# Column sums of a symmetrised matrix: added by VectorE at the end of each row step instead of by GpSimd

## The chip, the cores and the metric

One NeuronCore of one Trainium2 chip runs the kernel. Its engines have a queue each and run at the same time: TensorE (PE in the profile; PEld is its weight load), VectorE (DVE), ScalarE (ACT), GpSimd (POOL) and SyncE (SP), whose queue issues all the DMAs here. The metric is the device time of one execution in microseconds (us); a time quoted without more is the median of several runs.

## The reference, cut to what matters

```
A    = (adj + adj.T) / 2 + I                 # 2048 x 2048, fp32
deg  = A.sum(axis=1)
dinv = where(deg > 0, deg ** -0.5, 0)
N    = dinv[:, None] * A * dinv[None, :]
y    = (adj @ N) @ x
out  = layernorm(x + y)                      # rows of 512, eps 1e-5
```

The kernel computes adj @ (N @ x): with W = adj + adj.T + 2I it forms z = dinv/2 * (W @ (dinv * x)), and then adj @ z, the residual and the layernorm. So the first stage needs W (each row block plus the transposed column block), the degrees of all rows, and the product of W with u = dinv * x. Every fp32 operand is split into a high and a low part, and a product of two tiles is three matmul passes (high by high, high by low, low by high).

## The kernel before, in words

The matrix is a grid of 16 by 16 tiles of 128 by 128 (`NB` = 16); `NR` = 12 and `G` = 4, so tile columns 12 to 15 form the "lot" of a row and tile columns up to 11 lie in `store`. The first stage walks over the rows k = 0 to 15, one step each. Only the upper triangle is built; the rest is mirrored from it.

In step k, TensorE transposes the tiles of column k into PSUM in chunks of up to four (L426), and DVE adds each chunk to row k with `add_chunk` (L655: one SCALAR_TENSOR_TENSOR with a running row sum; from row 2 on all chunks go through one PSUM bank, so the transposes of a chunk wait until the chunk before is added). Between its chunks DVE also makes two things for row k-1: the low part of its lot (`lot_low`, L696) and the low part of u (`u_low`, L708), which wait for ACT's high parts. TensorE needs both for the matmuls of row k-1, which it does at the end of step k (`multiply_unit`, L403 to L405, five units of three passes per row; two of them at the end of step k, the other three between the chunks of step k+1).

The degree of row k is its row sum plus a column sum of what is above it. The column sums are kept per tile column in `col_acc`, 15 tiles: after row k is built, its tiles right of the diagonal are added into `col_acc` in three pieces: the next tile column alone ("near", signalled by `s_near`), the rest of the lot ("last", `s_ca`), and the rest of `store` ("main", `s_cb`). TensorE turns the near tile into a column sum by a matmul with ones (`col_sums`, L447, in step k+1, waiting on `s_near`). DVE then makes the degree (`degrees`, L662 to L675), and GpSimd takes the power -1/2 (L369) and the product with the positivity flag (L373), which gives `dinv`. ACT scales x with it (`u_high`, L572) in step k+1, after its first mirror copy.

Before, GpSimd does all three pieces of the column sums (L364), the roots (L369, L373) and the addition of 2I to the diagonal tile in `store` (L390). Its order in step k: near, root, dinv, last, main, diagonal tile. `lot_low` on DVE waits for `s_ca` and `s_near`, since it writes over what GpSimd reads. In steps 1 to 4 DVE has a further piece at the end of the step, the low part of column 0 (`first_low`, L684), and in steps 8 to 11 one quarter of a panel (`rest_low`, L717). From step 12 on the diagonal tile of the lot is added by DVE (L742) before `lot_low`.

The order on each engine is the order in which the code is written; nothing is scheduled by a planner. After step 15 come the matmuls with the mirrored panels and the whole second stage (768 passes at L403 to L405 for adj @ z), on which the change has no instruction.

Of the kernel before, what the change touches and what calls it, by code (L numbers as in the profile page):

```python
def build(nc, x, adj, out):
# [6 lines left out]
    ALU = mybir.AluOpType  # L8
# [5 lines left out]
    NB = N // P  # L14
    G = 4
    NR = NB - G
# [26 lines left out]
    with ctx:  # L43
# [10 lines left out]
        def sb(name, shape, dt):  # L54
            size = F
            for n in shape[1:]:
                size *= n
            return at(name, shape, dt, room(size))

        def sem(name):  # L60
            return ctx.enter_context(nc.semaphore(name))
# [21 lines left out]
        col_acc = sb("col_acc", [P, NB - 1, P], F32)  # L83
# [51 lines left out]
        s_const = sem("constants_made")  # L135
# [5 lines left out]
        s_add = sem("row_chunk_added")  # L141
# [8 lines left out]
        s_near = sem("next_col_acc_made")  # L150
        s_ca = sem("last_col_acc_made")
        s_cb = sem("col_acc_made")
# [42 lines left out]
        def lot(k, lots, part):  # L195
            j = slot_of(k)
            return lots[0][:, j, part] if j < KEPT else lots[1][:, j - KEPT, part]

        def lot_sum(k):
            return lot(k, lots_s, 0)  # L200
# [7 lines left out]
        def row(k, b0, b1):  # L208
            if b1 == 1:
                return c0[:, 0:1]  # L210
            if b0 >= NR:
                return lot_sum(k)[:, b0 - NR:b1 - NR]
            return store[:, b0 - 1:b1 - 1, k]
# [4 lines left out]
        def chunks_of(k):  # L218
            if k == 0:
                return [(0, 1), (1, 5), (5, 9), (9, NR), (NR, NB)]  # L220
            return [(b, min(b + CB, NR)) for b in range(k, NR, CB)] + [(max(k, NR), NB)]

        def chunk_at(k):
            return sum(len(chunks_of(j)) for j in range(k))
# [15 lines left out]
        def near_chunk(k):  # L240

            return chunk_at(k) + next(i for i, (b0, b1) in enumerate(chunks_of(k)) if b0 <= k + 1 < b1) + 1


        def last_part(k):
            return (max(k + 2, NR), NB) if k + 2 < NB else None

        def main_part(k):
            return (k + 2, NR) if k + 2 < NR else None

        def last_parts(k):
            return sum(last_part(j) is not None for j in range(k))

        def main_parts(k):
            return sum(main_part(j) is not None for j in range(k))
# [94 lines left out]
        @block.gpsimd  # L350
        def _(pool):
            nc.gpsimd.memset(ones[:], 1.0).then_inc(s_const, 1)
            nc.gpsimd.memset(ident[:], 0.0).then_inc(s_const, 1)
            nc.gpsimd.memset(ident2[:], 0.0).then_inc(s_const, 1)
            nc.gpsimd.memset(mhalf[:], -0.5).then_inc(s_const, 1)
            nc.gpsimd.memset(col_acc[:], 0.0).then_inc(s_const, 1)
            pool.wait_ge(s_const, 5)
            for t, v in ((ident, 1.0), (ident2, 2.0)):
                nc.gpsimd.affine_select(out=t[:], in_=t[:], compare_op=ALU.not_equal, fill=v, base=0,
                                        pattern=[[-1, P]], channel_multiplier=1).then_inc(s_ident, 1)  # L360
            pool.wait_ge(s_ident, 2)

            def accumulate(k, b0, b1, signal):
                nc.gpsimd.tensor_tensor(col_acc[:, b0 - 1:b1 - 1], col_acc[:, b0 - 1:b1 - 1], row(k, b0, b1),  # L364
                                        ALU.add).then_inc(signal, 1)

            def invert_root(k):
                pool.wait_ge(s_safe, k + 1)
                nc.gpsimd.tensor_tensor(deg_pow[:, k:k + 1], deg_safe[:, k:k + 1], mhalf[:],  # L369
                                        ALU.pow).then_inc(s_pow, 1)  # L370
                pool.wait_ge(s_pow, k + 1)
                pool.wait_ge(s_pos, k + 1)
                nc.gpsimd.tensor_tensor(dinv[:, k:k + 1], deg_pow[:, k:k + 1], deg_pos[:, k:k + 1],  # L373
                                        ALU.mult).then_inc(s_dinv, 1)

            for k in range(NB):
                if k < NB - 1:
                    if k >= 1:
                        pool.wait_ge(s_ca, last_parts(k))
                        pool.wait_ge(s_cb, main_parts(k))  # L380
                    pool.wait_ge(s_add, near_chunk(k))
                    accumulate(k, k + 1, k + 2, s_near)
                invert_root(k)
                if last_part(k):
                    accumulate(k, *last_part(k), s_ca)
                if main_part(k):
                    accumulate(k, *main_part(k), s_cb)
                if 1 <= k < NR:
                    diag = store[:, k - 1, k]
                    nc.gpsimd.tensor_tensor(diag, diag, ident2[:], ALU.add).then_inc(s_diag, 1)  # L390

            def rstd_of(q, j):
                pool.wait_ge(s_veps, q + 1)
                nc.gpsimd.tensor_tensor(rstd[:, j:j + 1], var_eps[:, j:j + 1], mhalf[:], ALU.pow).then_inc(s_rstd, 1)  # L394

            with pool.Fori(0, NB // 2) as i:
                for j in range(2):
                    rstd_of(2 * i + j, j)
# [251 lines left out]
        def _(dve):  # L650
            def add_chunk(k, i, b0, b1):
                dve.wait_ge(s_tc, chunk_at(k) + i + 1)
                w = row(k, b0, b1)
                bank = tp[bank_of(k, i)]
                nc.vector.scalar_tensor_tensor(w, bank[:, 0:b1 - b0], 1.0, w, ALU.mult, ALU.add,  # L655
                                               accum_out=part_sum[:, k, i:i + 1]).then_inc(s_add, 1)

            def degrees(k):
# [15 lines left out]
                                        ALU.max).then_inc(s_safe, 1)  # L674
                nc.vector.tensor_scalar(deg_pos[:, k:k + 1], deg[:, k:k + 1], -1.0, None, ALU.is_gt).then_inc(s_pos, 1)  # L675

            def add_col0(n):
                b0, b1 = chunks_of(0)[n + 1]
                nc.vector.tensor_tensor(c0[:, b0:b1], parked[n][:, 0:b1 - b0], c0[:, b0:b1], ALU.add).then_inc(s_c0, 1)
# [6 lines left out]
            def lot_low(k):  # L686
                dve.wait_ge(s_whi, k + 1)

                dve.wait_ge(s_ca, last_parts(k + 1))
                dve.wait_ge(s_near, min(k + 1, NB - 1))  # L690
                if 1 <= k < NR:
                    dve.wait_ge(s_tm, mirror_at(k) + 1)
                elif NR <= k < NB - 1:
                    dve.wait_ge(s_tm, MIRRORS + k - NR + 1)
                b = max(k, NR) - NR
                nc.vector.tensor_tensor(lot_lo(k)[:, b:G], lot_sum(k)[:, b:G], lot_hi(k)[:, b:G],  # L696
                                        ALU.subtract).then_inc(s_wlo, 1)
# [22 lines left out]
            def z_low(n, src):  # L720
# [2 lines left out]
                nc.vector.scalar_tensor_tensor(z_raw[:, n % 2, 1], src, dinv_half[:, m:m + 1], z_raw[:, n % 2, 0],  # L723
                                               ALU.mult, ALU.subtract).then_inc(s_zl, 1)

            dve.wait_ge(s_ident, 2)
            for k in range(NB):
                n = len(chunks_of(k))
                for i, (b0, b1) in enumerate(chunks_of(k)):
                    add_chunk(k, i, b0, b1)  # L730
                    if 1 <= k < NR and i == min(1, n - 2):
                        lot_low(k - 1)
                    if 1 <= k < NR and i == min(2, n - 2):
                        u_low(k - 1)
                degrees(k)
                if k == 0:
                    nc.vector.tensor_tensor(c0[:, 0], c0[:, 0], ident2[:], ALU.add).then_inc(s_d0, 1)
                    for n in range(len(FIRST)):
                        add_col0(n)
                if k >= NR:  # L740
                    diag = lot_sum(k)[:, k - NR]
                    nc.vector.tensor_tensor(diag, diag, ident2[:], ALU.add).then_inc(s_diagl, 1)  # L742
                if k > NR:
                    corner_low(k - 1)
                if k >= NR:
                    lot_low(k - 1)
                if k == NR:
                    u_low(k - 1)
                if k >= NR:
                    u_low(k)  # L750
                if 1 <= k <= len(FIRST):
                    first_low(k - 1)
                if NR - NC <= k < NR:
                    rest_low(0, range(k - NR + NC, k - NR + NC + 1))
# [97 lines left out]
```

## Time and profile before

| | us |
|---|---|
| median of 3 runs | 415.7 |
| lowest and highest | 414.57, 416.87 |
| the profiled execution's own time | 416.37 |
| its span, first to last instruction | 414.6 |
| PE busy in the span | 391.7 (94%) |
| DVE, ACT, POOL busy | 242.0, 113.2, 78.6 |

The span is cut into 40 slices of about 10.4 us in the page's second part; the row steps take the first eleven. A start time is counted from the first instruction. Busy time of PE includes the modelled end of each matmul, so that PE can look fully busy while its next matmul starts late; the time between the starts of two matmuls tells more than the share.

### The profile page before, as it was taken

The numbers are of one execution on the slowest core, as the hardware profiler recorded it, in microseconds if no ns is written. First come the engines' busy times: TensorE is split into PE (matmuls) and PEld (weight loads), VectorE is DVE, ScalarE is ACT, GpSimd is POOL, SyncE is SP. The second block draws the span as 40 slices with busy tenths as digits, with TensorE's granted clock in tenths as the row PEclk, the third lists the DMA queues.
The fourth block names the chain that finished last, engine by engine and source line by source line (L and its number), as shares of the span: only waits on it lengthen the run. The fifth ranks groups of instructions, "written<-read, shape, count | busy, mean of one in ns | idle before, by whom it ended". The sixth has DMA issues, their size and how long they took to land.

```text
span 414.6 us, 5411 instructions
## 1 busy us (share of the span) xinstructions
PE 391.7 (94%) x1822; PEld 322.8 (78%) x1822; DVE 242.0 (58%) x463; ACT 113.2 (27%) x195; POOL 78.6 (19%) x109
## 2 busy tenths in 40 slices
PE   3689999989999999999999999999999999999994
PEld 3567777776888888888888888888888888888883
DVE  0648777675344533333465227877778877777742
ACT  1125534543134422222222202222222222122110
POOL 2566878764100000000000000000000000000000
PEclk9779999999999999999999999999999999999998
DMA  8999556532005864226131165556655564555400
GB/s 237 303 315 317 159 171 191 154 115 71 0 2 115 184 158 101 51 69 135 39 102 40 43 156 147 138 150 152 152 151 152 143 147 133 146 136 145 113 25 25
DMA packets 73969, 54.76 MB, mean 132 GB/s; under 512 B 3552, under 2 KB 62048, under 8 KB 73952
## 3 DMA queue, kind: packets, MB, share of 16 engines
q1 hardware_dynamic: 73952, 54.54, 51.0%
q8 instruction: 10, 0.16, 0.2%
q14 instruction: 7, 0.06, 0.0%
HBM read 41.94 MB, written 4.19 MB: 111 GB/s over the span
## 4 chain that ended last, share of the span: by engine, by line
issue 72%; PE 12%; DVE 8%; POOL 3%; DMA 2%; SPq 2%; POOLq 0%; ACT 0%; DVEq 0%
DVE lots_r L696 4%; PE ps L403 3%; PE ps L404 3%; PE ps L405 3%; PE ps L426 2%; DMA lots_s<-adj 2%; DVE u_lo L708 2%; POOL rstd L394 1%; DVE lots_s L655 1%; PE ps L434 1%; DVE store L655 1%; POOL dinv L373 1%; POOL deg_pow L369 1%; SPq L297 0%; POOL col_acc L364 0%
## 5 line engine op out<-in xcount | busy, mean ns | idle before, releaser
L403 PE MATMUL ps<-z,w_hi 128*128 128x512 f32 x256 | 99.6, 389 | 0.0
L404 PE MATMUL ps<-z,w_hi 128*128 128x512 f32 x256 | 99.6, 389 | 0.0
L405 PE MATMUL ps<-z,w_lo 128*128 128x512 f32 x256 | 99.6, 389 | 0.0
L638 ACT ACTIVATE w_hi<-turned 128x512 fp32r<-128x512 f32 x64 | 39.8, 632 | 122.9 <-DVE turned L770 122.9
L403 PE MATMUL ps<-u_hi,w_hi 128*128 128x512 f32 x176 | 69.6, 395 | 0.0
L404 PE MATMUL ps<-u_lo,w_hi 128*128 128x512 f32 x176 | 68.5, 389 | 0.0
L405 PE MATMUL ps<-u_hi,store_lo 128*128 128x512 f32 x176 | 68.5, 389 | 0.0
L770 DVE STREAM_TRANSPOSE turned<-strips 128x512 f32<-128x512 f32 x64 | 65.5, 1069 | 0.0
L394 POOL TENSOR_TENSOR rstd<-var_eps,mhalf 128x1 f32<-128x1 f32 x16 | 8.8, 547 | 287.3 <-DVE var_eps L820 287.3
L404 PEld LDWEIGHTS ps<-z,w_hi 128*128 128x128 f32 x256 | 48.0, 188 | 10.1
L405 PEld LDWEIGHTS ps<-z,w_lo 128*128 128x128 f32 x256 | 48.0, 188 | 10.1
L403 PEld LDWEIGHTS ps<-z,w_hi 128*128 128x128 f32 x256 | 48.0, 188 | 9.8
L723 DVE SCALAR_TENSOR_TENSOR z_raw<-ps,dinv_half,z_raw 128x512 fp32r<-128x512 f32 x16 | 11.9, 750 | 73.2 <-ACT z_raw L593 73.2
L776 DVE TENSOR_TENSOR w_lo<-turned,w_hi 128x512 fp32r<-128x512 f32 x64 | 43.0, 680 | 2.5 <-ACT w_hi L638 2.5
L405 PEld LDWEIGHTS ps<-u_hi,store_lo 128*128 128x128 f32 x176 | 33.0, 188 | 7.0
L403 PEld LDWEIGHTS ps<-u_hi,w_hi 128*128 128x128 f32 x176 | 33.1, 188 | 6.6
L404 PEld LDWEIGHTS ps<-u_lo,w_hi 128*128 128x128 f32 x176 | 33.1, 188 | 6.4
L593 ACT ACTIVATE z_raw<-ps,dinv_half 128x512 fp32r<-128x512 f32 x16 | 10.9, 689 | 85.5 <-PE ps L405 75.7
L403 PE MATMUL ps<-u_hi,lots_r 128*128 128x512 f32 x64 | 29.1, 455 | 4.8 <-DVE u_lo L708 4.8
L813 DVE TENSOR_TENSOR y_out<-ps,x_res 128x512 f32<-128x512 f32 x16 | 11.1, 692 | 35.1 <-PE ps L405 35.1
L364 POOL TENSOR_TENSOR col_acc<-col_acc,store 128x128 f32<-128x128 f32 (+9 forms) x21 | 25.9, 1235 | 7.2 <-DVE store L655 7.1
L717 DVE TENSOR_TENSOR store_lo<-store,w_hi 128x512 fp32r<-128x512 f32 x40 | 25.2, 685 | 2.2 <-ACT w_hi L586 2.2
(78 smaller groups left out, 427.7 us busy)
## 6 DMA issues: line engine op xcount, KB each, us to landing
strips<-adj SPq DMA_DIRECT2D x64, 256.0 KB, 4.4
z<-z_raw SPq DMA_DIRECT2D x64, 128.0 KB, 2.4
u_x<-x SPq DMA_DIRECT2D x16, 256.0 KB, 4.3
x_res<-x SPq DMA_DIRECT2D x16, 256.0 KB, 2.7
out<-y_out SPq DMA_DIRECT2D x16, 256.0 KB, 2.1
lots_s<-adj SPq DMA_DIRECT2D x13, 256.0 KB, 4.1
store<-adj SPq DMA_DIRECT2D x2, 512.0 KB, 5.8
col_slot<-adj SPq DMA_DIRECT2D x1, 896.0 KB, 9.7
```

The source lines that it names most:

```text
L364: nc.gpsimd.tensor_tensor(col_acc[:, b0 - 1:b1 - 1], col_acc[:, b0 - 1:b1 - 1], row(k, b0, b1), ALU.add).then_inc(signal, 1)
L394: nc.gpsimd.tensor_tensor(rstd[:, j:j + 1], var_eps[:, j:j + 1], mhalf[:], ALU.pow).then_inc(s_rstd, 1)
L403: nc.tensor.matmul(out_, hi, mov_hi, start=first, stop=False)
L404: nc.tensor.matmul(out_, hi, mov_lo, start=False, stop=False)
L405: return nc.tensor.matmul(out_, lo, mov_hi, start=False, stop=last)
L638: nc.scalar.activation(w_hi2(j)[:, CB * g:CB * g + CB], turned[j][:, CB * g:CB * g + CB], ACT.Copy).then_inc(s_hi2, 1)
L696: nc.vector.tensor_tensor(lot_lo(k)[:, b:G], lot_sum(k)[:, b:G], lot_hi(k)[:, b:G], ALU.subtract).then_inc(s_wlo, 1)
L717: nc.vector.tensor_tensor(store_lo[:, REST[n] - 1, tiles], store[:, REST[n] - 1, tiles], hi_of(n)[:, tiles], ALU.subtract).then_inc(s_lo, 1)
L723: nc.vector.scalar_tensor_tensor(z_raw[:, n % 2, 1], src, dinv_half[:, m:m + 1], z_raw[:, n % 2, 0], ALU.mult, ALU.subtract).then_inc(s_zl, 1)
L770: nc.vector.transpose(turned[j][:, CB * g:CB * g + CB].rearrange("p t (q u) -> p u t q", u=NS), strips[j][:, :, g].rearrange("p u (t b) -> ...
L776: nc.vector.tensor_tensor(w2_lo[j][:, tiles], turned[j][:, tiles], w_hi2(j)[:, tiles], ALU.subtract).then_inc(s_lo2, 1)
L813: nc.vector.tensor_tensor(y_out[:, j], acc2[j], x_res[:, j], ALU.add).then_inc(s_res, 1)
```

## The change

DVE adds the three pieces and GpSimd keeps the roots and the diagonal tile. In rows 0 to 11 the pieces stand behind `degrees` (in step 0 behind the additions of column 0 too) and before `first_low` or `rest_low`. In rows 12 to 14 they stand ahead of the diagonal tile, with a wait of DVE on its own sums, since the diagonal addition and `lot_low` write over what they read.

```diff
@@ gpsimd
-            def accumulate(k, b0, b1, signal):
-                nc.gpsimd.tensor_tensor(col_acc[:, b0 - 1:b1 - 1], col_acc[:, b0 - 1:b1 - 1], row(k, b0, b1),
-                                        ALU.add).then_inc(signal, 1)
-
             for k in range(NB):
-                if k < NB - 1:
-                    if k >= 1:
-                        pool.wait_ge(s_ca, last_parts(k))
-                        pool.wait_ge(s_cb, main_parts(k))
-                    pool.wait_ge(s_add, near_chunk(k))
-                    accumulate(k, k + 1, k + 2, s_near)
                 invert_root(k)
-                if last_part(k):
-                    accumulate(k, *last_part(k), s_ca)
-                if main_part(k):
-                    accumulate(k, *main_part(k), s_cb)
                 if 1 <= k < NR:
                     diag = store[:, k - 1, k]
@@ vector
+            def accumulate(k, b0, b1, signal):
+                nc.vector.tensor_tensor(col_acc[:, b0 - 1:b1 - 1], col_acc[:, b0 - 1:b1 - 1], row(k, b0, b1),
+                                        ALU.add).then_inc(signal, 1)
+
+            def col_parts(k):
+                if k < NB - 1:
+                    if k >= 1:
+                        dve.wait_ge(s_ca, last_parts(k))
+                        dve.wait_ge(s_cb, main_parts(k))
+                    accumulate(k, k + 1, k + 2, s_near)
+                if last_part(k):
+                    accumulate(k, *last_part(k), s_ca)
+                if main_part(k):
+                    accumulate(k, *main_part(k), s_cb)
+
+            dve.wait_ge(s_const, 5)
             dve.wait_ge(s_ident, 2)
...
+                if k < NR:
+                    col_parts(k)
                 if k >= NR:
+                    if k < NB - 1:
+                        col_parts(k)
+                        dve.wait_ge(s_near, k + 1)
+                        dve.wait_ge(s_ca, last_parts(k + 1))
                     diag = lot_sum(k)[:, k - NR]
                     nc.vector.tensor_tensor(diag, diag, ident2[:], ALU.add).then_inc(s_diagl, 1)
```

On DVE, before, the end of step 2 and the first half of step 3 (`lots_s` is the lot of the row, `c_lo` the low part of column 0, `u_lo` that of u):

```order
L655 SCALAR_TENSOR_TENSOR lots_s_61,part_sum<-ps,lots_s_61 128x512
L662 TENSOR_REDUCE row_sum<-part_sum 128x1
L670 TENSOR_SCALAR deg<-ps,row_sum 128x1
L673 TENSOR_SCALAR deg_safe<-deg 128x1
L675 TENSOR_SCALAR deg_pos<-deg 128x1
L684 TENSOR_TENSOR c_lo<-c_58,w_hi 128x512
L655 SCALAR_TENSOR_TENSOR store,part_sum<-ps,store 128x4x128 x2
L696 TENSOR_TENSOR lots_r_63<-lots_s_61,lots_r_63 128x512
```

And the same place in the changed kernel:

```order
L641 SCALAR_TENSOR_TENSOR lots_s_61,part_sum<-ps,lots_s_61 128x512
L648 TENSOR_REDUCE row_sum<-part_sum 128x1
L656 TENSOR_SCALAR deg<-ps,row_sum 128x1
L659 TENSOR_SCALAR deg_safe<-deg 128x1
L661 TENSOR_SCALAR deg_pos<-deg 128x1
L664 TENSOR_TENSOR col_acc<-col_acc,store 128x128
L664 TENSOR_TENSOR col_acc<-col_acc,lots_s_61 128x512
L664 TENSOR_TENSOR col_acc<-col_acc,store 128x1024
L685 TENSOR_TENSOR c_lo<-c_58,w_hi 128x512
L641 SCALAR_TENSOR_TENSOR store,part_sum<-ps,store 128x4x128 x2
L697 TENSOR_TENSOR lots_r_63<-lots_s_61,lots_r_63 128x512
```

The three additions (near, last, main) now stand between the degree of row 2 and the first chunk of row 3, on which the transposes of its second chunk wait. "Main" is 128x1280 in row 0 and 128 columns shorter in each row after it, until it is gone in row 10.

On POOL, before, one step (that of row 2):

```order
L364 TENSOR_TENSOR col_acc<-col_acc,store 128x128
L369 TENSOR_TENSOR deg_pow<-deg_safe,mhalf 128x1
L373 TENSOR_TENSOR dinv<-deg_pow,deg_pos 128x1
L364 TENSOR_TENSOR col_acc<-col_acc,lots_s_61 128x512
L364 TENSOR_TENSOR col_acc<-col_acc,store 128x1024
L390 TENSOR_TENSOR store<-store,ident_80 128x128
```

And in the changed kernel, where GpSimd's steps are alike, two of them:

```order
L365 TENSOR_TENSOR deg_pow<-deg_safe,mhalf 128x1
L369 TENSOR_TENSOR dinv<-deg_pow,deg_pos 128x1
L376 TENSOR_TENSOR store<-store,ident_80 128x128
L365 TENSOR_TENSOR deg_pow<-deg_safe,mhalf 128x1
L369 TENSOR_TENSOR dinv<-deg_pow,deg_pos 128x1
```

The diagonal addition follows right behind the root and no longer behind the two longer additions.

On DVE, in the changed kernel, the end of step 12:

```order
L656 TENSOR_SCALAR deg<-ps,row_sum 128x1
L659 TENSOR_SCALAR deg_safe<-deg 128x1
L661 TENSOR_SCALAR deg_pos<-deg 128x1
L664 TENSOR_TENSOR col_acc<-col_acc,lots_s_61 128x128
L664 TENSOR_TENSOR col_acc<-col_acc,lots_s_61 128x256
L750 TENSOR_TENSOR lots_s_61<-lots_s_61,ident_80 128x128
L697 TENSOR_TENSOR lots_r_63<-lots_s_61,lots_r_63 128x512
L709 SCALAR_TENSOR_TENSOR u_lo<-u_x,dinv,u_hi 128x512 x2
```

Before, the two L664 rows are not there: the diagonal tile, `lot_low` of row 11 and `u_low` of row 11 follow the degree directly.

## Rows read from the trace of the kernel before

**Rows 1.** Waits, 0 to 125 us: engine line, waited for, total us, times, longest.
```profile
PE ps L403 <- DVE u_lo L708: 4.8, 9, 0.9
```

**Rows 2.** PE in time: start, us, instruction, idle before and releaser.
```profile
21.88 0.80 PE L403 MATMUL ps<-u_hi,lots_r 128*128 128x512 f32 x1 [0.63 <-DVE u_lo L708]
...
35.62 0.63 PE L426 MATMUL ps<-ident,col_slot 128*128 128x128 f32 x4
...
39.25 0.66 PE L426 MATMUL ps<-ident,col_slot 128*128 128x128 f32 x4 [0.68 <-DVE store L655]
...
47.25 0.51 PE L403 MATMUL ps<-u_hi,lots_r 128*128 128x512 f32 x1 [0.52 <-DVE u_lo L708]
...
54.27 0.50 PE L403 MATMUL ps<-u_hi,lots_r 128*128 128x512 f32 x1 [0.71 <-DVE u_lo L708]
...
59.74 0.39 PE L404 MATMUL ps<-u_lo,w_hi 128*128 128x512 f32 x1
59.97 0.40 PE L405 MATMUL ps<-u_hi,c_lo 128*128 128x512 f32 x1
60.60 0.50 PE L403 MATMUL ps<-u_hi,lots_r 128*128 128x512 f32 x1 [0.23 <-DVE u_lo L708]
...
78.41 0.50 PE L403 MATMUL ps<-u_hi,lots_r 128*128 128x512 f32 x1 [0.55 <-DVE u_lo L708]
...
95.41 0.50 PE L403 MATMUL ps<-u_hi,lots_r 128*128 128x512 f32 x1 [0.90 <-DVE u_lo L708]
```

**Rows 3.** Windows: PE, PEld, DVE, ACT, POOL busy, PEclk, DMA share, GB/s.
```profile
26.00:27.00 1.00, 1.00 (x5) 0.77 (x4) 0.00 (x0) 0.00 (x0) 1.00 (x1) 0.62 1.20 291
...
110.00:120.00 10.00, 10.00 (x48) 8.23 (x47) 5.41 (x17) 3.31 (x7) 0.92 (x2) 1.00 0.01 2
```

**Rows 4.** DVE in time: low parts of the lot and of u.
```profile
30.38 0.69 DVE L696 TENSOR_TENSOR lots_r<-lots_s,lots_r 128x512 fp32r<-128x512 f32 x1
...
31.34 0.75 DVE L708 SCALAR_TENSOR_TENSOR u_lo<-u_x,dinv,u_hi 128x512 fp32r<-128x512 f32 x1
...
36.91 2.08 DVE L696 TENSOR_TENSOR lots_r<-lots_s,lots_r 128x512 fp32r<-128x512 f32 x1
...
58.27 1.41 DVE L696 TENSOR_TENSOR lots_r<-lots_s,lots_r 128x512 fp32r<-128x512 f32 x1
59.60 0.95 DVE L708 SCALAR_TENSOR_TENSOR u_lo<-u_x,dinv,u_hi 128x512 fp32r<-128x512 f32 x1
...
76.33 1.16 DVE L696 TENSOR_TENSOR lots_r<-lots_s,lots_r 128x512 fp32r<-128x512 f32 x1 [0.89 <-issue]
...
93.74 0.95 DVE L696 TENSOR_TENSOR lots_r<-lots_s,lots_r 128x512 fp32r<-128x512 f32 x1
```

**Rows 5.** POOL in time: column sums and diagonal tile beside them.
```profile
57.55 1.57 POOL L364 TENSOR_TENSOR col_acc<-col_acc,store 128x640 f32<-128x640 f32 x1
59.08 0.92 POOL L390 TENSOR_TENSOR store<-store,ident 128x128 f32<-128x128 f32 x1
...
74.96 1.28 POOL L364 TENSOR_TENSOR col_acc<-col_acc,lots_s 128x512 f32<-128x512 f32 x1
```

**Rows 6.** DVE in time: ends of steps and first chunks of the next.
```profile
18.20 0.69 DVE L655 SCALAR_TENSOR_TENSOR store<-ps,store 128x512 f32<-128x512 f32 x1 [0.70 <-PE ps L426]
...
19.38 0.69 DVE L655 SCALAR_TENSOR_TENSOR store<-ps,store 128x512 f32<-128x512 f32 x1 [0.47 <-PE ps L426]
...
23.05 0.81 DVE L684 TENSOR_TENSOR c_lo<-c,w_hi 128x640 fp32r<-128x640 f32 x1
...
28.31 0.69 DVE L655 SCALAR_TENSOR_TENSOR store<-ps,store 128x512 f32<-128x512 f32 x1 [4.46 <-PE ps L426]
...
33.48 0.68 DVE L684 TENSOR_TENSOR c_lo<-c,w_hi 128x512 fp32r<-128x512 f32 x1
34.55 0.69 DVE L655 SCALAR_TENSOR_TENSOR store<-ps,store 128x512 f32<-128x512 f32 x1 [0.39 <-PE ps L426]
...
62.73 0.69 DVE L655 SCALAR_TENSOR_TENSOR store<-ps,store 128x512 f32<-128x512 f32 x1 [0.88 <-PE ps L426]
```

## The prediction, made before the changed kernel ran

> **What bounds the kernel now.** I read the busy shares by stretch first, then the waits of the first 125 us, then TensorE, DVE and GpSimd in time over the row steps. From the last row step on TensorE never stands: in the window 110:120 it is busy for 10.00 of 10 us at full clock [rows 3], and no line of the waits after 125 us names it. There the time is a sum of matmuls which the change doesn't touch. What can move is TensorE's standing in the row steps, up to 95.41. The reader is to see in the waits that TensorE stood nine times, 4.8 us in all, for the low part of u that DVE makes [rows 1]. That understates it. Two passes start 0.23 apart (59.74, 59.97), but the row of one is 0.39 to 0.40 long, so a stand is the bracket plus 0.17: at 60.60 it is 0.23 + 0.17 = 0.40 [rows 2]. The brackets of the nine are 0.63 (step 1), 0.52, 0.71, 0.23, 0.16 (steps 4 to 7), 0.55, 0.53, 0.51 (9 to 11) and 0.90 (12); five of them are shown. With 0.84 in step 3 (bracket 0.68, for DVE's third chunk) the row steps 3 to 12 hold some 6.5 us of standing [rows 2]: the most that this change could win behind step 2.
>
> Why DVE is late is in the pair of DVE and GpSimd. The low part of the lot takes 0.69 us when GpSimd is quiet (30.38) and 2.08, 1.41 and 0.95 when it adds column sums (36.91, 58.27, 93.74) [rows 4]. At 58.27 the instruction ends at 59.68; GpSimd's addition of 57.55 ends at 59.12, which is 0.56 earlier. So DVE stood until GpSimd was done and then ran. Next GpSimd's diagonal tile, begun at 59.08, takes 0.92 and holds the low part of u up to 0.95, against 0.75 alone [rows 4, 5]. [...] In steps 9 to 11 the form is another: the low part of the lot starts at 76.33, right after GpSimd's sum of the lot, begun at 74.96 with 1.28, has ended at 76.24; it waits for that sum [rows 4, 5].
>
> **What an addition costs on DVE.** 128x640 takes 0.81 and 128x512 0.68 to 0.69, so a tile more is 0.125, and one tile alone 0.69 - 3 x 0.125 = 0.31 [rows 4, 6]. The next instruction starts 0.08 before the end (59.60 against 59.68). A step adds near 0.23, last 0.61 and main: 1280 columns in step 0, 1.44; 1024 in step 2, 1.19; 640 in step 5, 0.81; nothing from step 10 on. That is 2.0 us in step 2, 1.6 in step 5, 0.8 in step 10, all of it behind the degree, against an idle time of DVE at that place of 0.39 (before 34.55) or 0.88 (before 62.73) [rows 6].
>
> **Steps 0 and 1: +0.9.** DVE was idle from 17.50 to 18.20. The train is 0.23 + 0.61 + 1.44 = 2.3, so the first chunk of row 1 starts near 19.7, 1.5 late. The idle 0.47 ahead of the second chunk and a bit beside it absorb 0.6 [rows 6]. The rest reaches the low part of u, on which TensorE starts at 21.88 [rows 2]: 0.9 late. The train of step 1 (2.1 us) is hidden: DVE idles 4.46 before 28.31 [rows 6]. If the 4.46 were gone, it would cost 1 to 2 us as in step 3.
>
> **Steps 3 to 5: +0.05.** Behind step 2 the train of 1.95 pushes DVE's next piece (33.48) and with it the first chunk of row 3 from 34.55 to 36.0, 1.5 late [rows 6]. TensorE needs that chunk for its transposes at 35.62; the add ended at 35.24, so 0.3 is slack, and TensorE is 1.2 late [rows 2, 6]. But then the low part of the lot no longer takes 2.08, and the old stand of 0.84 at 39.25 goes: +0.35. In step 4 the same sum (train 1.8, TensorE 1.4 late, old stand 0.69 and some 0.15 for a mirror) leaves +0.55 in total, in step 5 (train 1.65, 0.95 late, old stand 0.88) +0.05 in total. In these three steps the shorter low parts pay for the trains, and no more.
>
> **Steps 6 to 8: -0.8.** The train of 1.2 to 1.45 now fits: in step 6 the degree ends near 60.7, the train near 62.1, and the chunk that comes next isn't transposed before 62.3. The low part of u is ready 0.9 earlier than 60.55, and TensorE, free at 59.97 + 0.23 = 60.20, doesn't stand: -0.40 [rows 2, 4]. Steps 7 and 8 give 0.33 and 0.1.
>
> **Steps 9 to 11: -2.1.** The lot's column sum ends behind the degree of its own step, some 1.5 before 76.33; the low part of the lot starts when the chunk before it is added. Each stand of 0.55 + 0.17 = 0.72, 0.70 and 0.68 is gone [rows 2, 4]. DVE's new order there (near, last, main, a quarter of a panel, then the chunk) ends about as TensorE has the chunk ready; I find 0.5 us and more to spare for the low part of u.
>
> **Step 12: +0.35.** Here the sums stand ahead of the low parts, on the path to 95.41: near 0.23, last (two tiles) 0.36, a short wait 0.05; the low part of the lot falls from 0.95 to 0.69 [rows 4]. 0.64 - 0.26 = 0.38. Behind it TensorE has 3.5 us of ready units, and steps 13 to 15 stay covered.
>
> **Whom the train makes wait.** Behind it in DVE's queue is the next row's first chunk, told above. Beside it stand GpSimd's root, product and diagonal tile: by the turns shown, the product waits for the end of main, up to 1.3 us. ACT needs it only after its first mirror copy of the next step, and DVE needs ACT's result a further 2 us on; so I cost it at nothing. The diagonal tile (0.92 under contention, 0.46 by itself) may fall between two of DVE's instructions and hold the second by 0.3 in steps 2 to 4, where the train is on the path: between 0 and +0.9. I take +0.3, as GpSimd mostly gets its turn only when the train is over. The transposes, DMAs and all other queues keep their order; SP waits only for events that lie a step behind.
>
> [...]
>
> **The sum.** +0.9 + 0.05 - 0.8 - 2.1 + 0.35 + 0.3 = -1.3 us. Against the profiled execution's 416.4 that is 415.1; that execution was 0.7 above the median of 415.7, and what is compared is medians, so I predict 414.4. The case's own range is 413.0 to 415.6: without the delay by the diagonal tile and with half the delay of step 0 it is -2.0, with the full 0.9 for the tile -0.7, and the three runs alone lie 2.3 apart. A measurement of this kernel can tell about 0.5% (2.1 us) from no change.
>
> **Rival 1, slower: the turns go on and the train is paid in full.** GpSimd's product and diagonal tile, shut out by the train, come late and fall on the low parts of the lot and of u as its sums did before. Then nothing is won in steps 3 to 8, and the train costs what DVE's idle time doesn't hold: 1.2, 1.4 and 0.95 in steps 3 to 5, some 0.4 in each of 6 to 8; with +0.9 and +0.35 it is +6, less 2.1 for steps 9 to 11: +3.9, 419.6. It decides from the point where the diagonal tile ends later than the second chunk's add. For it: DVE's train is longer than its idle time in each step up to 5. Against it: GpSimd has some 1.2 us of work left per step and about 4 us before the low parts. I give it 0.10.
>
> **Rival 2: the clock comes back later.** TensorE's granted clock is 0.50 from before 17 us, 0.62 in the window 26:27 and 1.00 after [rows 3]; it fell while TensorE waited for row 1's data, and it rose after nearly 5 us of unbroken passes from 21.88. The passes of that stretch now begin 0.9 later. If the level stays down for as long behind them, +0.9 holds; if the rise comes at the same moment, it is +0.45, since the delayed passes run at full level. But step 2, from 27.7 on, has stands of TensorE again, and if the rise slips into it, about half of the 6.9 us until the first chunk of row 3 (34.55) [rows 6], which is TensorE's work in the way, takes twice as long: 1.7 us more than my case, 416.1, and up to 417.2 with the diagonal tile and the three runs' own spread. For it: the gap ahead of 21.88 grows. Against: the stretch of passes that follows is as long as before. 0.13, within 0.5% for the most part.
>
> [...]
>
> **Rival 3, faster: the trains of the early steps are covered.** If the chunk of row 1 is not on the path (TensorE at half clock is late itself), the trains of steps 2 and 3 are fully paid by the shorter low parts, step 5's stand of 0.88 goes, and the tile delays nothing, the sum is -0.9 - 0.8 - 2.1 + 0.35 = -3.4: 412.3. For it: behind every stand of steps 3 to 5 there is a low part of the lot of 1.9 to 2.1 us (36.91) [rows 4]. Against: the transposes of rows 3 to 5 wait for the chunk behind the train before the low comes. 0.22.
>
> **How the numbers follow.** My case has 0.55, rival 1 0.10, rival 2 0.13, rival 3 0.22. Faster by over 0.5% means under 413.6: rival 3 nearly whole and a fifth of mine, 0.32. Slower by over 0.5% means above 417.8: rival 1, and 0.05 of rival 2 and unknowns, 0.15. Within: 0.53. The range goes from 412.3, rival 3, to 417.2, rival 2 with all its additions; above it rival 1 is left out.
>
> **What would show it.** The low part of the lot at about 0.69 in all steps from 3 on, and no stand of TensorE for the low part of u in steps 6 to 11 (the nine waits of that kind down to two or three). New stands at L426 for DVE's first chunk in steps 3 to 5, about 1 us each. TensorE's first pass of row 0 near 22.8. The stand before 95.41 at 1.4 instead of 1.07. The window after step 12 as busy as before. I am wrong if low parts above 1 us remain in steps 3 to 8, if L426 stands in steps 6 and later, or if the clock's rise moves by more than 1 us.

## The result, and the profile after

| | before | changed |
|---|---|---|
| median of 20 runs, us | 416.13 | 414.62 |
| lowest to highest | 413.94 to 417.48 | 413.58 to 415.58 |
| profiled execution: own time, span | 416.37, 414.6 | 414.46, 412.7 |

The ratio is 0.9966, 95% interval 0.9955 to 0.9976: 1.4 us faster (1.0 to 1.9). That is less than the 0.5% from which the prediction counted a difference as told from no change, and twenty runs of each kernel do tell it from none. 414.4 was forecast.

The first part of the page of the changed kernel, after its head:

```profile
span 412.7 us, 5414 instructions
PE 388.6 (94%) x1822; PEld 322.0 (78%) x1822; DVE 253.5 (61%) x502; ACT 112.9 (27%) x195; POOL 35.0 (8%) x70
```

DVE carries 11.5 us more and POOL 43.6 us less than before, and neither number says what the time does. The waits of the first 125 us of the changed kernel do (engine line, waited for, total us, times, longest):

```profile
PE ps L412 <- DVE store L641: 4.4, 6, 1.4
...
PE ps L389 <- DVE u_lo L709: 1.9, 2, 1.3
```

The nine waits of TensorE for the low part of u, 4.8 us [rows 1], are down to two, 1.9 us. In their place stand six waits at the transposes (L412 is L426 of before, L389 to L391 are L403 to L405) for DVE's chunk additions, 4.4 us in all; before there were four, 1.5 us in all. TensorE in time shows where both kinds are:

```profile
22.69 0.79 PE L389 MATMUL ps<-u_hi,lots_r 128*128 128x512 f32 x1 [0.59 <-DVE u_lo L709]
...
37.39 0.66 PE L412 MATMUL ps<-ident,col_slot 128*128 128x128 f32 x4 [1.42 <-DVE store L641]
...
45.44 0.66 PE L412 MATMUL ps<-ident,col_slot 128*128 128x128 f32 x4 [1.36 <-DVE store L641]
...
52.62 0.55 PE L412 MATMUL ps<-ident,col_slot 128*128 128x128 f32 x3 [0.41 <-DVE store L641]
...
93.46 0.50 PE L389 MATMUL ps<-u_hi,lots_r 128*128 128x512 f32 x1 [1.34 <-DVE u_lo L709]
```

37.39, 45.44 and 52.62 are the second chunks of rows 3, 4 and 5, late because DVE's first chunk stood behind the additions; 93.46 is the stand of step 12, 1.34 in place of 0.90 [rows 2]. Between 52.62 and 93.46 TensorE has no wait.

The cleanest measure is the time from one row's first transpose to the next row's (the row `ps<-ident,store 128x128 x1` of each step, from row 12 on with `lots_s`; 17.05, 27.68, 33.92 and so on before, 17.57, 27.88, 34.13 after):

| step | 1 | 2 | 3 | 4 | 5 | 6 | 7 | 8 | 9 | 10 | 11 | 12 |
|---|---|---|---|---|---|---|---|---|---|---|---|---|
| before | 10.63 | 6.24 | 7.49 | 7.32 | 7.04 | 6.32 | 6.05 | 5.75 | 6.02 | 5.74 | 5.52 | 7.78 |
| changed | 10.31 | 6.25 | 8.12 | 8.11 | 6.61 | 5.83 | 5.59 | 5.55 | 5.17 | 4.94 | 4.73 | 8.21 |
| difference | -0.32 | 0.01 | 0.63 | 0.79 | -0.43 | -0.49 | -0.46 | -0.20 | -0.85 | -0.80 | -0.79 | 0.43 |

Steps 3 to 12 sum to -2.17. Step 13 takes 7.29 and 7.30. So the small net result of these ten steps is a loss of 1.4 us in two of them (3 and 4), one of 0.4 in a third (12), and a gain of 4.0 in seven others.

DVE at the end of step 3 in the changed kernel, and the low part of the lot after it:

```profile
42.15 0.28 DVE L664 TENSOR_TENSOR col_acc<-col_acc,store 128x128 f32<-128x128 f32 x1
42.35 0.68 DVE L664 TENSOR_TENSOR col_acc<-col_acc,lots_s 128x512 f32<-128x512 f32 x1
42.95 1.09 DVE L664 TENSOR_TENSOR col_acc<-col_acc,store 128x896 f32<-128x896 f32 x1
43.97 0.81 DVE L685 TENSOR_TENSOR c_lo<-c,w_hi 128x384 fp32r<-128x384 f32 x1
44.70 0.68 DVE L641 SCALAR_TENSOR_TENSOR store<-ps,store 128x512 f32<-128x512 f32 x1
...
46.75 0.69 DVE L697 TENSOR_TENSOR lots_r<-lots_s,lots_r 128x512 fp32r<-128x512 f32 x1
```

The three additions run from 42.15 to 44.04, back to back, at the durations that were forecast (0.28, 0.68, 1.09). The low part of column 0 (43.97) takes 0.81 where the same 384 columns took 0.55 before (at 41.26). The low part of the lot is 0.69 here. The same instruction took 1.93 in the kernel before, and its peer in step 3 took 2.08 [rows 4]:

```profile
44.40 1.93 DVE L696 TENSOR_TENSOR lots_r<-lots_s,lots_r 128x512 fp32r<-128x512 f32 x1
```

GpSimd beside them:

```profile
42.25 0.59 POOL L365 TENSOR_TENSOR deg_pow<-deg_safe,mhalf 128x1 f32<-128x1 f32 x1 [6.08 <-DVE deg_safe L659]
42.92 0.19 POOL L369 TENSOR_TENSOR dinv<-deg_pow,deg_pos 128x1 f32<-128x1 f32 x1
43.06 1.30 POOL L376 TENSOR_TENSOR store<-store,ident 128x128 f32<-128x128 f32 x1
```

The root takes 0.59 beside DVE's additions, no more than elsewhere (0.55 to 0.59), and the product (42.92 to 43.11) gets through where "last" ends (43.03), though main is next in DVE's queue. The diagonal tile begins at 43.06, is over 0.32 us behind main's end (44.04), at 44.36, and took 1.30 where it took 0.46 at 28.33 before. DVE's next piece, behind main, is held by 0.26 meanwhile.

### The profile page after: what moved, and what is told of

It is laid out like the page before. It is cut to its first block, busy times and chain, and to the rows that moved or that the text cites. A ratio compares the mean times of both kernels' runs of the same rounds, so it can differ in the third digit from the quotient of the medians.

```text
span 412.7 us, 5414 instructions
## 1 busy us (share of the span) xinstructions
PE 388.6 (94%) x1822; PEld 322.0 (78%) x1822; DVE 253.5 (61%) x502; ACT 112.9 (27%) x195; POOL 35.0 (8%) x70
## 4 chain that ended last, share of the span: by engine, by line
issue 71%; PE 18%; DVE 7%; DMA 1%; POOL 1%; SPq 0%; POOLq 0%; DVEq 0%
PE ps L389 4%; PE ps L391 4%; PE ps L390 4%; PE ps L412 3%; DVE col_acc L664 2%; PE ps L420 2%; DMA store<-adj 1%; POOL rstd L380 1%; DVE store L641 1%; DVE lots_s L641 1%; PE ps L403 1%; PE ps L401 1%; DVE lots_r L697 1%; DVE c_lo L685 1%; DVE c L680 1%
## 5 line engine op out<-in xcount | busy, mean ns | idle before, releaser
L389 PE MATMUL ps<-z,w_hi 128*128 128x512 f32 x256 | 99.6, 389 | 0.0
L391 PE MATMUL ps<-z,w_lo 128*128 128x512 f32 x256 | 99.6, 389 | 0.0
L389 PE MATMUL ps<-u_hi,w_hi 128*128 128x512 f32 x176 | 69.7, 396 | 0.0
L391 PE MATMUL ps<-u_hi,store_lo 128*128 128x512 f32 x176 | 68.5, 389 | 0.0
L389 PEld LDWEIGHTS ps<-z,w_hi 128*128 128x128 f32 x256 | 48.0, 188 | 10.1
L391 PEld LDWEIGHTS ps<-z,w_lo 128*128 128x128 f32 x256 | 48.0, 188 | 9.8
L391 PEld LDWEIGHTS ps<-u_hi,store_lo 128*128 128x128 f32 x176 | 33.0, 188 | 6.9
L389 PEld LDWEIGHTS ps<-u_hi,w_hi 128*128 128x128 f32 x176 | 33.1, 188 | 6.8 <-DVE c_lo L685 0.4
L389 PE MATMUL ps<-u_hi,lots_r 128*128 128x512 f32 x64 | 28.0, 438 | 1.9 <-DVE u_lo L709 1.9
L391 PE MATMUL ps<-u_hi,lots_r 128*128 128x512 f32 x64 | 25.6, 400 | 0.0
```

The source lines that it names most:

```text
L389: nc.tensor.matmul(out_, hi, mov_hi, start=first, stop=False)
L391: return nc.tensor.matmul(out_, lo, mov_hi, start=False, stop=last)
```

## The experiments

All were timed beside the kernel before on the same chip, 4 to 12 runs each; the ratio is to the kernel before, with its 95% interval. In all but two, a table of owners decides for each row and piece whether DVE or GpSimd adds it; each engine waits on the counters of the pieces that the other may have added:

```diff
-                if k < NB - 1:
+                if k < NB - 1 and OWNER(k, "near") == "P":
...
                     accumulate(k, k + 1, k + 2, s_near)
                 invert_root(k)
-                if last_part(k):
+                if last_part(k) and OWNER(k, "last") == "P":
```

and the same with "D" in DVE's queue, at the places of the change.

**Rows 0 to 4 alone on DVE.**

```diff
+            return "D" if k <= 4 else "P"
```

Expected:

> The column sums of rows 0 to 4 alone go to DVE; rows 5 to 14 stay on GpSimd. Theory 1 (the gain and the loss lie in different steps: the trains cost in steps 0 to 5, the gain comes from steps 6 to 11): slower than before by 0.9 (step 0) plus 1.0 (steps 3 to 5 as the trace of the change shows them: +0.63, +0.79, -0.43), so +1.5 to +1.9 us, ratio 1.004; stands of TensorE for DVE's first chunk in steps 3, 4 and 5 of 1.4, 1.4 and 0.4 us. Theory 2 (what counts is only how often DVE is held by GpSimd's sums): faster, since the longest holds, 2.08 and 1.93 us, lie in steps 3 and 4: -1 to -2 us, ratio 0.996.

Measured: 417.42 against 415.58 us, ratio 1.0041 (1.0027 to 1.0056), +1.7 us. This is theory 1's number; theory 2 is out, since the longest holds are gone here and the kernel is slower. Steps 3 to 5 take 8.08, 8.13 and 6.62, +0.98, as in the change. Step 6 takes 5.91, 0.41 less than before, which the expectation had left out. TensorE stands at the second chunks of rows 3, 4 and 5:

```profile
36.51 0.65 PE L433 MATMUL ps<-ident,col_slot 128*128 128x128 f32 x4 [1.39 <-DVE store L662]
...
44.56 0.66 PE L433 MATMUL ps<-ident,col_slot 128*128 128x128 f32 x4 [1.36 <-DVE store L662]
...
51.74 0.55 PE L433 MATMUL ps<-ident,col_slot 128*128 128x128 f32 x3 [0.42 <-DVE store L662]
```

and the waits for the low part of u from 66.57 on are as before.

**Rows 5 to 11 alone on DVE.**

```diff
+            return "D" if 5 <= k <= 11 else "P"
```

> The column sums of rows 5 to 11 alone go to DVE. Theory 1: all of the gain and none of the loss. Steps 6, 7, 8 give 0.49, 0.46, 0.20 and steps 9 to 11 give 0.85, 0.80, 0.79 as in the trace of the change, and step 12 some 0.3 since its own sums stay on GpSimd: -3.6 to -3.9 us, ratio 0.991. Theory 2 (holds alone count): these steps have the shorter holds (1.4 us and less), so less than the whole change gives: -1 us, ratio 0.998.

Measured: 412.3, ratio 0.9917 (0.9900 to 0.9934), -3.4 us (-4.2 to -2.7), for which theory 2 had -1. Steps 6 to 12 take 6.12, 5.61, 5.56, 5.16, 4.94, 4.73 and 7.52, and between 53.15 and 90.69 TensorE has no wait.

**Row 0 alone on DVE.**

```diff
+            return "D" if k == 0 else "P"
```

> Only row 0's column sums (2.3 us on DVE behind the additions of column 0) go to DVE. Theory 1: the first chunk of row 1 starts near 19.6 and the first pass of row 0 near 22.7, and the time rises by 0.4 to 0.9 us (0.4 if the granted clock rises at the same moment as before, 0.9 if it rises as much later): ratio 1.0015. Rival (the clock comes back a stretch later because of the longer gap): +2 us or more, ratio 1.005, with the granted clock at 0.50 past 28 us. Rival (row 1's data come late anyway): no change, ratio 1.000.

Measured: 416.62, ratio 1.0022 (1.0005 to 1.0039), +0.9 us (0.2 to 1.6). That rules out no change, and it holds the 0.9 of the forecast and the 0.4; the rival with 2 us lies outside. The trace does not show the loss where it was expected. The first chunk of row 1 begins at 18.51 and the first pass of row 0 at 21.61, not near 19.6 and 22.7, and no later than before (21.88):

```profile
18.51 0.68 DVE L662 SCALAR_TENSOR_TENSOR store<-ps,store 128x512 f32<-128x512 f32 x1
```
```profile
21.61 0.79 PE L410 MATMUL ps<-u_hi,lots_r 128*128 128x512 f32 x1 [0.60 <-DVE u_lo L734]
```

The train is 2.2 us long, close to the forecast 2.3, but it begins at 16.30 here and at 17.39 in the change, since DVE's additions of column 0 ended 1.1 us earlier in this execution.

The moment of the clock's rise differs between executions too. Three windows of 1 us each (the last four columns are GpSimd, granted clock, DMA share, GB/s), row 0 alone on DVE, the whole change, and rows 5 to 11 alone:

```profile
27.00:28.00 1.00, 1.00 (x6) 0.78 (x5) 0.00 (x0) 0.00 (x0) 1.00 (x1) 0.80 1.19 292
```
```profile
25.00:26.00 1.00, 1.00 (x4) 0.82 (x3) 1.00 (x2) 0.00 (x0) 1.00 (x1) 0.60 1.11 295
```
```profile
24.00:25.00 1.00, 1.00 (x5) 0.81 (x4) 0.00 (x0) 0.00 (x0) 0.93 (x2) 0.68 1.19 294
```

The level comes back near 27.4, 25.8 and 24.6 (26.8 before, [rows 3]), and step 1 takes 10.99, 10.31 and 9.43 us. The kernel with rows 5 to 11 on DVE has the same instructions in steps 0 and 1 as the kernel before, where step 1 takes 10.63. So a single trace can't size this term; only the timed rounds can.

**The sum of the lot alone, rows 8 to 10.**

```diff
+            return "D" if part == "last" and 8 <= k <= 10 else "P"
```

> Only the piece 'last' (the sum of the lot) of rows 8 to 10 goes to DVE; near, main and everything else stay on GpSimd. Theory 1: in steps 9 to 11 it is the wait of the low part of the lot for this sum that made TensorE stand 0.7 us each, and it goes: the low part of row 8's lot starts near 75.6 instead of 76.33, -2.1 to -2.4 us, ratio 0.9945. Theory 2 (the two engines excluding each other, not the wait, made DVE late there): main and the diagonal tile now fall on the low parts and hold them as long, so under 0.7 us is won, ratio 0.999.

Measured: 412.93, ratio 0.9929 (0.9910 to 0.9948), -2.95 us (-3.7 to -2.2). Three instructions that change engines give twice what the whole change gives. Steps 9 to 12 take 5.17, 4.96, 4.73 and 7.50: -0.85, -0.78, -0.79 and -0.28, together -2.7. Step 12 gains because GpSimd's near of row 12 starts 2.01 us after the row's first transpose instead of 2.47 and is over when the low part of the lot begins, which takes 0.68 (at 90.39) in place of 0.95 [rows 4]; the expectation had left this out. GpSimd still holds DVE's two low parts of row 8 in this kernel:

```profile
74.44 0.89 DVE L722 TENSOR_TENSOR lots_r<-lots_s,lots_r 128x512 fp32r<-128x512 f32 x1
75.25 0.94 DVE L734 SCALAR_TENSOR_TENSOR u_lo<-u_x,dinv,u_hi 128x512 fp32r<-128x512 f32 x1
```

They take 0.2 more each than 0.68 and 0.75, beside GpSimd's main (74.05 to 74.78) and diagonal tile (74.75 to 75.66), and it costs nothing: the low part of u is ready at 76.19, and TensorE's pass that needs it starts at 76.77, right behind the pass before. The wait for the sum was the cause in steps 9 to 11, not the holds.

**Near and last on DVE, main on GpSimd, all rows.**

```diff
+            return "P" if part == "main" else "D"
```

> In all rows DVE adds near and last, GpSimd adds main right behind the root (its own order: root, product, main, diagonal tile). Theory 1: the train on DVE shrinks to 0.84 us in each step, so step 0 costs nothing and steps 3 to 5 lose at most 0.5 us each at DVE's first chunk, less than the old stands of 0.85; GpSimd's main starts 1.3 us earlier than before and mostly ends ahead of the low parts. Steps 3 to 5 give -0.8, 6 to 8 give -1.1, 9 to 11 give -2.4, step 12 +0.4: -4.0 us, ratio 0.990. Rival (any work of GpSimd beside DVE holds it): holds of 1 us and more remain in steps 3 to 7, and only steps 9 to 11 gain: -1.5 us, ratio 0.996, no better than the change.

Measured: 412.09 against 415.99, ratio 0.9899 (0.9881 to 0.9916), -4.2 us. Theory 1's number is inside the interval, the rival's 0.996 is not. Steps 3, 4 and 5 take 6.82, 6.95 and 6.04, each shorter than before. One thing had not been foreseen, in step 0 (DVE, GpSimd and TensorE):

```profile
16.62 1.53 DVE L685 TENSOR_TENSOR col_acc<-col_acc,store 128x128 f32<-128x128 f32 x1
```
```profile
15.11 2.90 POOL L367 TENSOR_TENSOR col_acc<-col_acc,store 128x1280 f32<-128x1280 f32 x1
```
```profile
18.21 0.58 PE L454 MATMUL ps<-ones,col_acc 128*128 128x1 f32 x2 [0.62 <-DVE col_acc L685]
```

DVE's near of row 0 begins at 16.62 in the middle of GpSimd's main, which ends at 18.01, and takes 1.53 instead of 0.28; TensorE's column sum of row 1 waits 0.62 for it. Before, GpSimd added this piece long ahead, at 10.29, while DVE was still building the row.

**Split by row.**

```diff
+            return ("P" if part == "main" else "D") if k <= 4 else ("D" if k <= 11 else "P")
```

> Rows 0 to 4: near and last on DVE, main on GpSimd. Rows 5 to 11: all on DVE. Rows 12 to 14: all on GpSimd as before. Theory 1: the terms add: steps 3 to 5 -0.8, 6 to 8 -1.15, 9 to 11 -2.4, step 12 -0.3: -4.7 us, ratio 0.989, faster than the kernel before and than the change. Rival (holds of DVE by main in rows 0 to 4 remain): the same as rows 5 to 11 alone, -3.7, ratio 0.991.

Measured: 410.82, ratio 0.9874 (0.9858 to 0.9890), -5.2 us (-5.9 to -4.6). The interval holds the sum of the terms, -4.7, and not the rival's -3.7.

**Rows 12 to 14 alone on DVE.**

```diff
+            return "D" if k >= 12 else "P"
```

> Only rows 12 to 14 go to DVE. Theory 1: the sums stand on the path to the last stand of TensorE in step 12, near 0.23, last 0.36, a wait of 0.05, less a hold of 0.26: +0.35 to +0.45 us, ratio 1.001; steps 13 to 15 are covered. Rival (step 12 has slack): 0, ratio 1.000.

Measured: 416.41, ratio 1.0011 (0.9995 to 1.0026), +0.5 us (-0.2 to 1.1). By the time alone this is inconclusive. By the trace step 12 takes 8.24 against 7.78: +0.46.

The three thirds of the change, rows 0 to 4, 5 to 11 and 12 to 14, add to 0.0041 - 0.0083 + 0.0011 = -0.0031, and the whole change has -0.0034.

**Main cut to one tile.**

```diff
-            return (k + 2, NR) if k + 2 < NR else None
+            return (k + 2, k + 3) if k + 2 < NR else None
```

> The changed kernel with main cut to its first tile in every row: part of the column sums is left out. It measures what main costs on DVE. Theory 1: the train falls from 2.3, 2.0, 1.8 and 1.7 us in rows 0, 2, 3 and 4 to 1.1; step 0's loss of 0.9 goes, the stands of 1.4, 1.4 and 0.4 us at DVE's first chunk in steps 3 to 5 fall to 0.5, 0.4 and 0; nothing changes from step 6 on: 2.5 to 3.2 us below the changed kernel, -4.0 to -4.7 against before, ratio 0.990. Rival (main is mostly hidden even in the early steps): within 0.7 us of the changed kernel, ratio 0.996.

Measured: 411.38, ratio 0.9880 (0.9860 to 0.9900), -5.0 us (-5.8 to -4.2): 3.6 us below the changed kernel by the ratios, somewhat more than expected. Steps 3 to 5 take 7.19, 7.34 and 6.05 against 8.12, 8.11 and 6.61, 2.3 of it. Steps 6 to 12 are as in the changed kernel, within 0.02 each, so the rest falls to steps 0 and 1, where single traces can't size it. The first chunk is still waited for in steps 3 and 4, less long:

```profile
36.35 0.66 PE L412 MATMUL ps<-ident,col_slot 128*128 128x128 f32 x4 [0.49 <-DVE store L641]
...
43.61 0.65 PE L412 MATMUL ps<-ident,col_slot 128*128 128x128 f32 x4 [0.56 <-DVE store L641]
```

**The diagonal tile cut to one column.**

```diff
-                    nc.gpsimd.tensor_tensor(diag, diag, ident2[:], ALU.add).then_inc(s_diag, 1)
+                    nc.gpsimd.tensor_tensor(diag[:, 0:1], diag[:, 0:1], ident2[:, 0:1], ALU.add).then_inc(s_diag, 1)
```

> The changed kernel with GpSimd's addition to the diagonal tile of store cut to one column: the rest of that addition is left out. In the trace of the change it holds the piece behind main (low part of column 0) by 0.26 us in steps 1 to 4. Theory 1: without it DVE's first chunk comes 0.26 earlier in rows 3, 4 and 5, and steps 3 to 5 together are 0.3 to 0.8 us shorter: against the kernel before -1.8 to -2.3 us, ratio 0.995. Rival (the hold is not on the path): the same as the change, ratio 0.9966.

Measured: 413.48 against 415.97, ratio 0.9940 (0.9917 to 0.9962), -2.5 us (-3.5 to -1.6), where the whole change has -1.4. The two intervals overlap (0.9955 to 0.9962), so the times alone don't decide; the trace does. The low part of column 0 behind main is free of its hold, 0.55 instead of 0.81:

```profile
43.39 0.55 DVE L685 TENSOR_TENSOR c_lo<-c,w_hi 128x384 fp32r<-128x384 f32 x1
```

and steps 3, 4 and 5 take 7.85, 7.90 and 6.30, which is 0.27, 0.21 and 0.31 less than in the changed kernel.

**Split by row, row 0 on GpSimd.**

```diff
+            return "P" if k == 0 or k >= 12 else (("P" if part == "main" else "D") if k <= 4 else "D")
```

> As split by row, but row 0's three sums stay on GpSimd too. In the split by row DVE's near of row 0 was held by GpSimd's main (1.53 us) and TensorE waited 0.62 us for it in step 1, and the wait of the first chunk was 0.5 longer. Theory 1: step 1 goes back to what it was before the change and 0.3 to 0.9 us more are won: -5.3 to -6.0 us against before, ratio 0.9865. Rival (row 1's data bound step 1, and the moment of the clock's rise decides the rest): the same as the split by row, ratio 0.9875.

Measured: 410.13 against 415.97, ratio 0.9840 (0.9815 to 0.9865), -6.7 us (-7.7 to -5.6), for which -5.3 to -6.0 was expected: the fastest kernel of this study, 5.2 us below the changed one by the ratios. Step 1 takes 10.79 (11.42 in the split by row), steps 3 to 12 take 6.58, 6.86, 6.03, 5.82, 5.60, 5.55, 5.17, 4.93, 4.73 and 7.49. The step of its ratio over the split by row, 0.0034, is at the edge of what the two intervals can tell. TensorE's waits in it, 0 to 125 us:

```profile
PE ps L433 <- DVE store L662: 0.9, 3, 0.5
PE ps L410 <- DVE u_lo L734: 1.2, 2, 0.6
```

Of the 6.3 us before (4.8, and 1.5 at the transposes) 2.1 are left.

## Why the prediction was right, and where its terms were off

The mechanism was the one forecast: trains of additions in steps 0 and 2 to 4 that DVE's idle time doesn't hold, the holds of the low parts and the wait for the lot's sum gone from step 5 on, and a longer path in step 12. The time agrees, 414.6 for 414.4, and so does the change, -1.4 for -1.3. By steps, the +0.9 of the runs with row 0 alone and the -2.17 of steps 3 to 12 give -1.27. A part of this agreement is luck: steps 3 to 5 with the tile came out 0.6 dearer than forecast and steps 6 to 11 gave 0.7 more, and inside steps 3 to 5 two errors cancel as well.

- **What an addition costs on DVE: right.** Near took 0.28, last 0.68 to 0.69, and main of rows 0 to 5 1.49, 1.37, 1.21, 1.09, 0.96 and 0.83, within 0.06 of the forecast rate.
- **Steps 0 and 1, +0.9: the size is borne out, the path only in part.** Row 0 alone cost 0.9 with 0.2 to 1.6. In the profiled execution of the change the first chunk of row 1 began at 19.59 (19.7 forecast) and the first pass at 22.69 (22.8), but there the data of row 1 came 0.5 later too (17.57 for 17.05), and step 1 was shorter than before, since the clock rose a microsecond earlier. With row 0 alone on DVE the first pass came at 21.61, and with rows 0 to 4 at 21.82, both no later than the 21.88 of before. From the end of DVE's additions of column 0 to the first pass it is 4.4 us before and 5.2 in the four kernels with row 0's whole train on DVE, about the forecast delay. But that end lies anywhere between 16.4 and 17.5, and when it is early, nothing is lost: in the split by row with row 0 on GpSimd it is at 16.4 too, and the first pass comes at 21.87. How much of the 0.9 is this path is not shown.
- **Steps 3 to 5, +0.05, and the diagonal tile, +0.3: together +0.35 forecast, +0.99 measured.** The tile was a mis-sized term. It held the piece behind main by 0.26 to 0.27 after every one of rows 1 to 4, as the last thing ahead of the next row's first chunk; with it cut, steps 3 to 5 fell by 0.79. I had taken 0.3 out of a range to 0.9, on the ground that GpSimd's turn would mostly come when the train is over. No row of before shows that ground. In each of rows 1 to 9 of the change the tile ended 0.31 to 0.33 behind main, so its turn came at the boundary between main and the next piece. Without the tile the three steps are at 22.05 against 21.85, +0.2 for the +0.05. That these two are close is luck. The prediction takes the old stand from how late the train makes TensorE in each step: 1.2 - 0.84, 1.4 - 0.84 and 0.95 - 0.88. That is +0.35, +0.55 and +0.05, together +0.95, but only the last, called "in total", went into the sum; read as running totals the three would give step 5 a gain of 0.50, for which its 0.95 - 0.88 has no reason. Without the tile the steps measured +0.36, +0.58 and -0.74. So steps 3 and 4 were sized rightly and step 5 was not: TensorE was to be 0.95 late there; its stand has a bracket of 0.41 with the tile and none without. DVE is ahead in step 5. Its last piece of row 4's degree, before and in the change:

```profile
48.36 0.14 DVE L675 TENSOR_SCALAR deg_pos<-deg 128x1 f32<-128x1 f32 x1
```
```profile
49.26 0.14 DVE L661 TENSOR_SCALAR deg_pos<-deg 128x1 f32<-128x1 f32 x1
```

  Row 5's first transpose starts at 48.73 and 50.36, so the degree is 0.37 ahead of it before and 1.10 in the change: step 4's two low parts take 1.4 us less, and the train starts 0.73 earlier against TensorE. In step 3 the same gain is lost, since DVE then waits 0.58 (before 40.84) for the transposes of row 3's fourth chunk, which row 4 doesn't have.
- **Steps 6 to 11, -2.9 forecast, -3.59 measured.** The stands were read 0.11 too small. Behind a stand the first pass of TensorE takes longer. In the kernel before, L403 at 78.41 [rows 2] is followed by L404 0.34 later, where in running passes it is 0.23 (59.74 to 59.97, [rows 2]):

```profile
78.75 0.40 PE L404 MATMUL ps<-u_lo,lots_r 128*128 128x512 f32 x1
```

  So a stand costs its bracket, plus 0.17 for the end that the record models, plus 0.11 for the restart: 0.55 + 0.28 = 0.83, for 0.85 measured in step 9. Step 8 has a stand too short for a bracket (72.07 to 72.39, 0.09 more than 0.23) and the same 0.11 behind it, together its 0.20. Six times 0.11 is the 0.7 that was missing. The stands of steps 3 to 12, some 6.5 us in the prediction, add to 6.3 by its own numbers.
- **Step 12, +0.38: +0.43** in the change, +0.46 with rows 12 to 14 alone.
- **Whom the train makes wait: better than feared.** The product was to wait for main, up to 1.3 us, an estimate from the turns at 58 to 60 us of before. In every row with a main it took 0.19 to 0.35 and ended ahead of main; nobody waited for ACT's result in steps 1 to 7. In steps 8 to 11 DVE waited 0.19 to 0.45 for ACT's high part of u, which has no effect on TensorE.
- **Rival 1, the train in full with nothing won**, fell: the low part of the lot took 0.68 to 0.69 in all steps. **Rival 2, the clock:** the later start of row 0's passes did not bring a later rise. With all of row 0 on DVE the level rose near 25.1, 25.8, 26.0, 27.1 and 27.4, before at 26.8. The latest rises, near 28.4, came with main on GpSimd and in the split by row, whose passes of row 0 began at 22.29 and 22.89. What the moment of the rise goes with is the moment of the fall, which lies ahead of row 0's passes in all traces: the level fell at 15.6 in the change, at 16.5 before and at 18.1 in the two last named. Two windows with the fall in them, the change and main on GpSimd (granted clock in the third column from the end):

```profile
15.00:16.00 1.00, 0.00 (x0) 0.00 (x0) 1.00 (x4) 0.20 (x2) 0.74 (x2) 0.78 1.15 318
```
```profile
18.00:19.00 1.00, 0.79 (x4) 0.79 (x5) 1.00 (x3) 0.00 (x0) 0.01 (x1) 0.56 1.20 290
```

  In eleven of the twelve traces the rise is 10.2 us behind the fall; with rows 5 to 11 on DVE it fell at 17.8 and rose already at 24.6. At the level of 0.50 the passes of row 0 start 0.43 apart in the kernel before (23.32 to 23.75), at 1.00 0.23. So no trace shows the change to the passes of row 0 moving the rise. **Rival 3, early trains covered**, fell with the stands at L412. Its number (412.3) was reached by moving only rows 5 to 11, that is by leaving these trains out.

Where GpSimd's turn comes can be read in row 2 of the change, from DVE's last and main and from GpSimd's product and diagonal tile:

```profile
34.05 0.68 DVE L664 TENSOR_TENSOR col_acc<-col_acc,lots_s 128x512 f32<-128x512 f32 x1
34.65 1.21 DVE L664 TENSOR_TENSOR col_acc<-col_acc,store 128x1024 f32<-128x1024 f32 x1
```
```profile
34.42 0.35 POOL L369 TENSOR_TENSOR dinv<-deg_pow,deg_pos 128x1 f32<-128x1 f32 x1
34.73 1.44 POOL L376 TENSOR_TENSOR store<-store,ident 128x128 f32<-128x128 f32 x1
```

The product begins at 34.42, in the middle of last, and ends at 34.77, 0.04 behind last's end and well ahead of main's (35.86), though main was next in DVE's queue. The tile ends at 36.17, 0.31 behind main's end. In rows 1 to 9 the product ended 0.04 to 0.08 behind last.

## What to carry to other kernels

A change that moves work between two engines should be costed by place, not by engine: here the same additions cost 0.6 to 0.8 us a row in the two steps where the receiving engine's idle time is shorter than they are, and gave 0.8 us a row where one of them was waited for. When a change comes out near zero, split it along its loop index before giving it up or taking it; here the parts were +0.4%, -0.8% and +0.1%, and the split that keeps the good ones, with the longest piece left behind where it doesn't fit, gave -1.6%. Where a trace names a wait, the instruction that is waited for is worth moving alone: three of them gave 0.7%.

## What the runs showed of the hardware that I had not expected

- In rows 1 to 9 of the change GpSimd's product ended where DVE passed from one addition to the next, though they stand back to back in DVE's queue and the next begins 0.08 us before the first ends: the product at 42.92 took 0.19 while last ended at 43.03, and main, begun at 42.95, kept its 1.09. DVE's instruction behind main was held, by 0.26 in row 3 (0.81 for 0.55) beside GpSimd's 128x128 addition.
- In the kernel before, TensorE's first pass behind the stand of each of steps 4 to 12 is followed by the next 0.33 to 0.34 us later, at a granted clock of 1.00, where running passes are 0.23 apart: 0.11 beside the stand itself. It isn't the waiting alone: the first pass behind a group of transposes, where TensorE waits for nothing, is followed by the next 0.31 later (34.71 to 35.02 before), and not 0.23. The cause is not shown.
- The moment at which the clock rises in step 1 varies between executions over 24.6 to 28.4 us, also where the instructions ahead of it are the same (26.8 and 24.6 for the kernel before and for rows 5 to 11), and step 1 takes between 9.43 and 11.70 us. The mean granted clock of the runs differs as well: of the nineteen runs of the kernel before that were timed beside the first four experiments, the two fastest (414.13 and 414.34 us) had a mean granted clock of 0.992 and 0.993, all others 0.984 to 0.988. How much of the spread of the runs is due to it was not measured. A single profile shouldn't be used to size anything in steps 0 and 1.
